# First attention's values from seven tiles of 128 tokens, with row moves inside SBUF

## The edit

The padding of the fourteen first batches now holds the tokens of the last two: 14 slots of 8 take 2 x 56 tokens. GpSimd writes them, high and low part, once at the start, in place of the zeros. `values` computes seven tiles of 128 token rows instead of eight of 120; the V rows of the last two batches come out in rows 56 to 63 and 120 to 127 of the seven tiles. After the seventh copy to `v`, the sync engine issues 14 transfers from SBUF to SBUF per group, each 8 partitions of 512 f32 (2 KB each), that put these rows together in `v[:, 7]`. TensorE waits for all 14 before the last pair of the first head's `pv` of the group. The two banks change roles, so that the last tile uses the same one as before. In the diff `VT` is 7 and `PAD` is 8.

```diff
         @block.sync
             with sp.Fori(1, NG + 1) as g:
                 for m in range(4):
+                    if m == O_:
+                        sp.wait_ge(v_evac, g * VT)
+                        for j in range(2 * VT):
+                            at = SLOT * (j // VT) + PAD * (j % VT)
+                            rows = SLOT * (j % 2) + S
+                            sp.dma_start(v[at:at + PAD, VT, :], v[rows:rows + PAD, j // 2, :]).then_inc(v_moved, 16)
                     units = G if m in (Q_, K_) else 2
...
         @block.gpsimd
-            for t in (xt_h, xt_l):
-                pool.memset(t[:, :, :, S:SLOT].bitcast(F32), 0.0).then_inc(zeroed, 1)
             pool.memset(ident[:], 0.0).then_inc(consts, 1)
...
             pool.wait_ge(consts, 14)
+            pool.wait_ge(d_xT[1], 16)
+            pool.tensor_copy(pads(xt_h), pad_tokens()).then_inc(pad_hi, 1)
+            pool.wait_ge(pad_hi, 1)
+            pool.tensor_tensor(pads(xt_l), pad_tokens(), pads(xt_h).bitcast(F32), ALU.subtract).then_inc(pad_lo, 1)
             pool.memset(v2[:], 0.0).then_inc(consts, 1)
...
         @block.scalar  (group, i == 0)
-                        for j in range(PAIRS):
-                            act.wait_ge(v_ready, g * PAIRS + j + 1)
-                            act.copy(v[0:ROWS, j, :], b_vo[j % 2][0:ROWS, :]).then_inc(v_evac, 1)
+                        for j in range(VT):
+                            act.wait_ge(v_ready, g * VT + j + 1)
+                            act.copy(v[:, j, :], b_vo[(j + 1) % 2][:]).then_inc(v_evac, 1)
...
         @block.tensor  (pv)
-                pe.wait_ge(v_evac, (g + 1) * PAIRS)
+                pe.wait_ge(v_evac, (g + 1) * VT)
...
+                    if i == 0 and pair == VT and c == 0 and r == 0:
+                        pe.wait_ge(v_moved, (g + 1) * 2 * VT * 16)
...
         (values)
+                if g == 0:
+                    pe.wait_ge(pad_hi, 1)
+                    pe.wait_ge(pad_lo, 1)
-                for j in range(PAIRS):
+                for j in range(VT):
                     if j >= 2:
-                        pe.wait_ge(v_evac, g * PAIRS + j - 1)
-                    xs = [tuple(t[:, k, 2 * j:2 * j + 2, :].rearrange("p b s -> p (b s)")[:, 0:ROWS]
+                        pe.wait_ge(v_evac, g * VT + j - 1)
+                    xs = [tuple(t[:, k, 2 * j:2 * j + 2, :].rearrange("p b s -> p (b s)")
                                 for t in (xt_h, xt_l)) for k in range(KD)]
-                    three(b_vo[j % 2][0:ROWS, :],
+                    three(b_vo[(j + 1) % 2][:],
```

More of the change, by code:

```diff
@@ L24 @@
 PAIRS = NB // 2
+VT = PAIRS - 1
+PAD = SLOT - S
 HALF = N // 2
@@ L150, in build @@
         d_w = [sem(f"d_w{m}") for m in range(4)]
-        zeroed, consts, still_zero = sem("zeroed"), sem("consts"), sem("still_zero")
+        pad_hi, pad_lo, consts, still_zero = sem("pad_hi"), sem("pad_lo"), sem("consts"), sem("still_zero")
         x_hi_act, x_hi_dve, x_lo = sem("x_hi_act"), sem("x_hi_dve"), sem("x_lo")
@@ L160, in build @@
         z_ready, z_hi, z_lo = sem("z_ready"), sem("z_hi"), sem("z_lo")
-        v_ready, v_evac = sem("v_ready"), sem("v_evac")
+        v_ready, v_evac, v_moved = sem("v_ready"), sem("v_evac"), sem("v_moved")
         o_ready, o_added = sem("o_ready"), sem("o_added")
@@ L218, in head_blocks, with pads, pad_tokens @@
             return hmask[SLOT * r:SLOT * (r + 1), :].unsqueeze(1).unsqueeze(3).broadcast_to([SLOT, 4, HG, S])
+        def pads(t):
+            return t[:, :, 0:2 * VT, S:SLOT]
+        def pad_tokens():
+            return xraw[:, :, 2 * VT:NB, :].rearrange("p k b s -> p k (b s)").rearrange("p k (j q) -> p k j q", q=PAD)
         def value_bank(n):
@@ L355, in group @@
                     if i == 2:
-                        pool.wait_ge(v_ready, (g + 1) * PAIRS)
+                        pool.wait_ge(v_ready, (g + 1) * VT)
                         for h in range(2):
@@ L464, in stage_keys @@
                 act.wait_ge(x_lo, 4)
+                act.wait_ge(pad_lo, 1)
                 act.copy(staged(n), b_vo[n % 2][:, 0:HALF]).then_inc(keys_staged, 1)
@@ L494, in group @@
                         if n == 2 and i == 2:
-                            act.wait_ge(v_ready, (g + 1) * PAIRS)
+                            act.wait_ge(v_ready, (g + 1) * VT)
                             split_hi(V_, half(V_, 0), w_landed(V_, g + 1))
@@ L775, in group @@
                         add_o(g - 1)
-            dve.wait_ge(zeroed, 2)
             group(0, first=True)
@@ L1104, in project @@
                     if j < 2:
-                        pe.wait_ge(v_evac, (g + 1) * PAIRS + PAIRS - 1 + j)
+                        pe.wait_ge(v_evac, (g + 1) * VT + VT - 1 + j)
                     else:
@@ L1127, in group @@
                         pe.wait_ge(consts, 7)
-                        pe.wait_ge(zeroed, 2)
                     else:
@@ L1147, in latent_keys @@
                 if n < 2:
-                    pe.wait_ge(v_evac, PAIRS - 1 + n)
+                    pe.wait_ge(v_evac, VT - 1 + n)
                 else:
```

## The computation

```python
q = jnp.einsum('bsd,hed->bhse', x, W_Q)        # 16 heads of 128
k = jnp.einsum('bsd,hed->bhse', x, W_K)
v = jnp.einsum('bsd,hed->bhse', x, W_V)
scores = jnp.einsum('bhse,bhme->bhsm', q, k) * scale   # then causal mask
pattern = jax.nn.softmax(scores, axis=-1)
z = jnp.einsum('bhsm,bhme->bhse', pattern, v)
out = jnp.einsum('bhse,hde->bsd', z, W_O)
```

## Where the time went without the edit

| | |
|---|---|
| time, median of 3 | 322.57 us |
| the profiled execution's time | 322.2 us |
| its span | 320.5 us |
| TensorE matmul busy | 303.9 us (95%) |
| VectorE / ScalarE / GpSimd busy | 158.0 / 157.7 / 115.8 us |
| ScalarE copies of V from PSUM | 32, 586 ns each |
| DMA | 13.08 MB read from HBM |
| mean granted TensorE clock | 0.997 of full speed |

### One profiled run, no edit

The page is one execution under the profiler, slowest core; times in us unless marked ns, Lnnn a source line. Parts: engine busy times, 40 slices in busy tenths (PEclk is TensorE's granted clock), DMA queues, the critical chain, the costliest instruction groups (busy, mean ns, idle before and its releaser), DMA issues.

```text
span 320.5 us, 7967 instructions
## 1 busy us (share of the span) xinstructions
PE 303.9 (95%) x3297; PEld 256.1 (80%) x3297; DVE 158.0 (49%) x318; ACT 157.7 (49%) x329; POOL 115.8 (36%) x127
## 2 busy tenths in 40 slices
PE   6999988799999999999999999999999899999993
PEld 2677867578988887998888898888887788787782
DVE  3860699830224440113333022442888899565565
ACT  3484654542057754036764205773456657525351
POOL 8210399980026630014641002666342444301111
PEclk9999999999999999999999999999999999999998
DMA  6971000034000160000043000011000000000011
GB/s 217 259 238 71 2 3 2 1 92 173 2 2 2 31 235 0 2 0 2 2 127 139 0 2 2 2 28 42 0 0 2 0 3 2 2 2 0 0 58 58
DMA packets 8927, 14.47 MB, mean 45 GB/s; under 512 B 3008, under 2 KB 6592, under 8 KB 8896
## 3 DMA queue, kind: packets, MB, share of 16 engines
q1 hardware_dynamic: 8896, 14.00, 13.8%
HBM read 13.08 MB, written 0.92 MB: 44 GB/s over the span
## 4 chain that ended last, share of the span: by engine, by line
PE 73%; DVE 13%; ACT 4%; issue 4%; POOL 3%; DMA 1%; POOLq 0%; SPq 0%; ACTq 0%; DVEq 0%
PE b_vo L995 29%; PE b_qk L995 20%; PE b_z L1065 4%; PE b_st L1050 4%; DVE k L748 3%; PE b_z L995 3%; PE b_st L995 2%; PE b_z L1247 2%; PE b_st L1031 2%; POOL w_l L335 2%; DMA xraw<-xT 1%; PE b_st L1260 1%; PE b_vo L1315 1%; DVE raw L915 1%; DVE rs L894 1%
## 5 line engine op out<-in xcount | busy, mean ns | idle before, releaser
L335 POOL TENSOR_TENSOR w_l<-raw,w_h 128x256 fp32r<-128x256 f32 (+1 forms) x50 | 50.3, 1012 | 89.7 <-ACT w_h L428 89.7
L995 PE MATMUL b_qk<-xt_h,w_h 128*128 128x448 f32 x128 | 48.9, 382 | 1.3 <-ACT qT L443 1.3
L995 PE MATMUL b_qk<-xt_h,w_l 128*128 128x448 f32 x128 | 46.9, 366 | 0.0
L995 PE MATMUL b_qk<-xt_l,w_h 128*128 128x448 f32 x128 | 46.9, 366 | 0.0
L710 DVE TENSOR_REDUCE mx<-b_st 120x8 f32<-120x448 f32 x16 | 10.0, 624 | 60.4 <-PE b_st L1050 60.4
L443 ACT COPY qT<-b_qk 128x448 f32<-128x448 f32 x32 | 17.2, 537 | 40.2 <-PE b_qk L995 38.4
L735 DVE TENSOR_TENSOR acc<-b_vo,acc 128x512 f32<-128x512 f32 (+1 forms) x16 | 10.0, 624 | 51.9 <-PE b_vo L995 51.9
L995 PE MATMUL b_vo<-w_h,z_h 128*128 128x256 f32 x112 | 31.8, 284 | 0.3 <-POOL w_l L335 0.3
L328 POOL TENSOR_TENSOR probn<-prob,rinv 120x448 f32<-120x448 f32 x16 | 15.9, 996 | 43.0 <-DVE rinv L722 43.0
L995 PE MATMUL b_vo<-w_l,z_h 128*128 128x256 f32 x112 | 31.3, 280 | 0.0
L995 PE MATMUL b_vo<-w_h,z_l 128*128 128x256 f32 x112 | 31.3, 280 | 0.0
(11 more groups left out here) (168 smaller groups left out, 683.7 us busy)
## 6 DMA issues: line engine op xcount, KB each, us to landing
raw<-weights SPq DMA_DIRECT2D x18, 512.0 KB, 4.2
xraw<-xT SPq DMA_DIRECT2D x2, 448.0 KB, 4.5
acc<-x SPq DMA_DIRECT2D x1, 896.0 KB, 5.8
raw<-weights SPq DMA_DIRECT2D x2, 384.0 KB, 6.9
out<-acc SPq DMA_DIRECT2D x3, 256.0 KB, 2.2
ctx_raw<-ctxT SPq DMA_DIRECT2D x2, 238.0 KB, 7.7
raw<-weights SPq DMA_DIRECT2D x2, 128.0 KB, 3.3
av<-wk SPq DMA_DIRECT2D x1, 128.0 KB, 6.6
```

Of the source, the lines that this page charges most:

```text
L335: pool.tensor_tensor(cols(w_l), cols(raw), cols(w_h).bitcast(F32), ALU.subtract).then_inc(w_lo[m], 1)
L995: last = pe.matmul(out_, a, b, start=(start and n == 0), stop=(stop and n == len(steps) - 1), **kw)
```

## Measured

| | before | after |
|---|---|---|
| time, median | 322.38 us (322.16 to 322.73, 4 runs) | 317.23 us (316.89 to 318.6, 4 runs) |
| profiled execution, span | 322.2, 320.5 us | 316.89, 314.7 us |
| TensorE matmul busy | 303.9 us | 298.5 us |
| ScalarE copies of V | 32 of 586 ns | 28 of 588 ns |
| mean granted clock | 0.997 | 0.990 |

A forecast was written before the change was run, and what follows sets the result against it. The prediction took TensorE to bound the kernel where the change acts, in the values stage. Its terms summed as 322.6 - 5.6 - 0.2 + 0.5 = 317.3 us, range 315.6 to 319.8.

The forecast's parts named there:

- a tile fewer, four times: Values stage: one tile costs TensorE about 1.40 us, so one fewer in each of four groups takes 5.6 us off.
- the start: Early on, VectorE's cast of x and GpSimd's memset, now behind two pad operations: on average no more than -0.2 us.
- the moves in group 0: First pv of group 0: last move lands at 33.0 us, last pair comes at 33.5, nearly a tie; 0.5 us added.
- the first outcome: At the start, the cast slips in ahead of the memset; TensorE gains about 1 us; taken as a little likelier.
- The strongest way to a slower time: Group 0 moves issue at 0.75 us each, costing 4.5 us, and the cast is held 2.1 us more: 323.6 us.

The follow-up runs named there:

- a second trace: The kernel before with its values matmuls 128 columns wide, the 8 zero padding tokens kept in the stationary operand: 321.42 us, ratio 0.9958.

## Review

### Why the prediction was right, and where its terms were off

The main cause is what was forecast: TensorE bounds the values stage, and one tile fewer in each of four groups takes its time off the path. In groups 1 to 3, where the values stage alone changed on the path, each group became 1.6 to 1.7 us shorter. The forecast was 317.3 us and the measured time 317.23 us, but that the two lie so close is luck: three terms had the wrong size, and the errors nearly cancel:

| term | forecast | measured | by which run |
|---|---|---|---|
| a tile fewer, four times | -5.6 us | -6.7 us | pitch 1.36 us; 8 x 1.40 - 7 x 1.36 = 1.68 a group |
| the start | -0.2 us | -1.35 us | memset moved alone: 322.53 to 321.18 us |
| the moves in group 0 | +0.5 us | +2.2 to +2.4 us | moves per tile 314.99, no moves 314.79, changed kernel 317.23 us |
| sum | -5.3 us | -5.65 to -5.85 us | the whole change: medians -5.15, profiled spans -5.8 us |

The medians show 0.5 to 0.7 us less than the terms add up to; the changed kernel's four runs spread over 1.7 us (316.89 to 318.6), so this is no sign of a further term.

**The tile.** The prediction took 1.40 us a tile from the spacing of the copies and said that the number of rows, 120 or 128, doesn't enter. That step failed. The tiles came 1.36 us apart with 128 token rows, which are the columns of the stationary operand, the one that a weight load puts into TensorE; and the kernel before, still with eight tiles but with 128 instead of 120 such columns, ran in 321.42 instead of 322.53 us. The wider tile brought 7 x 0.04 = 0.28 us a group beside the 1.40 of the tile that went. The Trainium skill, TensorE: Matmul & The Clock Gate, section LDWEIGHTS, gives a weight load its number of columns divided by 1.2 in ns, which by our estimate is 100 ns for 120 columns and 107 ns for 128. This case's loads took 181 and 188 ns, so the step of 7 ns agrees and the size doesn't; and the pace of the pairs of load and matmul went the other way, 0.233 us with 120 columns and 0.227 us with 128.

**The start.** The prediction read that VectorE's cast of x (2.51 us) was held by GpSimd's memset, and saw two outcomes, a gain of about 1 us if the cast now went first, a loss of about 2 us if it did not; it put them together as -0.2. That sum doesn't hold by its own figures, as a gain of 1 us that is a little likelier than a loss of 2 us averages to a loss of some 0.3 us. The reading was right and the first outcome came: the cast took 0.40 us, and the kernel before with just the memset put behind it ran 1.35 us faster. There was no race for the cast to win: x arrived at 7.7 us, VectorE began at once, and GpSimd's pad work, which stands ahead of the memset and waits for the same transfer, began 0.10 us later; the memset followed at 9.44 us, not near 8.5 as forecast. The Trainium skill, SBUF — State Buffer, section SBUF: two separate sides, describes a port pair that VectorE and GpSimd share as an exclusive lock held for a whole instruction; the trace agrees, as the cast, beside a memset that ended at 10.23 us, took 2.51 us and ended at 10.48 us, and took 0.40 us without it.

**The moves.** The prediction put the last landing at 33.0 us by 14 issues of 0.40 us and 2.2 us to land, a near tie with the 33.5 us at which TensorE would need it, and added 0.5 us. The failed size is the issue. The 0.40 us was the shortest row of a small transfer; an issue of 8 partitions x 2 KB took 0.62 us at least and one began every 0.68 us on average (8.9 us from the first to the fourteenth). The landing came 1.97 us after the start of its issue. The 2.2 us, taken from the stores of the result at the kernel's end, are counted from there too, so the prediction, which added them behind all fourteen issues, counted one issue of 0.40 us too many, which hid a little of the error. With the measured spacing and landing the same sum reads 25.2 + 8.9 + 2.0 = 36.1 against 33.5, a wait of 2.6 us, and TensorE waited 2.54. The Trainium skill, DMA: Bandwidth & Descriptors, section Anatomy of one DMA, gives a fixed cost of about 2.0 us for a transfer that GpSimd issues, which is another path than the sync engine's; the landing here, 1.97 us, is near it. The term that decided was the spacing of the issues.

Most of the wait reached the end: the kernel took 314.79 us without the moves and 314.99 us with each move issued behind its own tile, against 317.23 us, that is 2.2 to 2.4 us less, of which 0.1 to 0.3 us is a later start of the changed kernel in the profiled executions. The way is this: the first head's `pv` feeds `z_l` on VectorE, and the key expansions that bound group 0 stand behind it. Without the moves `z_l` (the low part of the first head's result) began at 33.63 instead of 35.62 us. In the later groups the output projection lies between, and no wait of TensorE for moves is seen, as forecast. TensorE's granted clock fell after the wait (0.56 for 3.9 us), which cost almost nothing more: TensorE's scores of the next head ended at 44.03 us, while VectorE, busy with the expansions until 36.80 + 7.12 = 43.92, could not have used them earlier by more than 0.1 us.

The strongest way to a slower time assumed 0.75 us an issue and a cast held behind the memset. The first half was near the truth (0.68 us), the second didn't happen, and by that sum only both together would have undone the gain.

### What to carry to other kernels

Price a string of small transfers by its spacing at the issuing engine, 0.68 us each here, and start each as soon as its data is there: the same 14 moves, issued tile by tile instead of behind the last tile, took about 2.2 us off. Before an engine's first long operation is placed, look at what other engine it holds: one memset put 1.8 us later gained 1.35 us. And where TensorE sets the pace, try filling up a stationary operand that stops a little short of 128 columns, even with zeros: here 120 to 128 brought 1.1 us over 192 matmuls. Other widths and other moving operands were not tried.

### What the runs showed of the hardware that had not been expected

- fp32r matmuls of 512 columns followed each other every 0.227 us with a stationary operand of 128 columns and every 0.233 us with one of 120, though the load of the latter was shorter (181 against 188 ns). The four kernels with 128 columns showed the one, the two with 120 the other. Why, the runs don't say.
- VectorE's subtraction `xt_l`, two operations, took 1.16 us in all beside GpSimd's memset, in the kernel before with the memset late, and 1.64 us beside GpSimd's pad subtraction in the changed kernel, while the cast was held by the memset (2.51 us). In a second trace the cast took 3.23 us and again ended 0.24 us behind the memset. So which pairs of operations hold each other depends on both.
- An idle time of 2.5 us on TensorE was followed by 3.9 us at a granted clock of 0.56, in a kernel whose mean clock is 0.99; with no such wait in group 0 it stayed at 1.00.
